# Softmax attention dealt over 64 gaps, with inverse sums and key halves moved by transfers

## The chip, the cores and the metric

The program runs on one core of a Trainium2 chip. The engines meant here are TensorE (PE; its weight loads are PEld), VectorE (DVE), ScalarE (ACT), GpSimd (POOL) and SyncE (SP), which issues transfers. The metric is device time in microseconds (us) of one execution of the whole program, as a median of several runs.

## The reference

A sequence of two blocks over x of 8 batches, 512 tokens, 256 channels: attention, feed-forward, attention, mixture of experts, each with a residual and a layer norm. Only the first attention is changed:

```python
b, n, dim = x.shape                      # 8, 512, 256
g = HEADS // KV_HEADS                    # 16 query heads, 4 key heads of 64
q = (x @ Wq).reshape(b, n, HEADS, DIM_HEAD).transpose(0, 2, 1, 3)
kv = (x @ Wkv).reshape(b, n, 2 * KV_HEADS, DIM_HEAD)
k = kv[:, :, :KV_HEADS].transpose(0, 2, 1, 3)
v = kv[:, :, KV_HEADS:].transpose(0, 2, 1, 3)
q = q * cos + _rotate_half(q) * sin
k = k * cos + _rotate_half(k) * sin
k = jnp.repeat(k, g, axis=1)
v = jnp.repeat(v, g, axis=1)
dots = jnp.einsum('bhid,bhjd->bhij', q, k) * SCALE
attn = jax.nn.softmax(dots, axis=-1)
out = jnp.einsum('bhij,bhjd->bhid', attn, v)
out = out.transpose(0, 2, 1, 3).reshape(b, n, HEADS * DIM_HEAD)
return out @ Wo + bo                     # then x + this, and a layer norm
```

## The kernel before

`attention(..., softmax=True, "soft")` is the first of five stages that follow one another; each begins when the one before has ended. The same function, with other arguments, is the second attention (tiles `decay_...`). Its tiles begin with `soft_`.

A batch is one turn. Its 512 tokens are four tiles of 128. Letters name the steps, as the code's keys do. T turns x over (transposes through TensorE, L377). Q and KV project a token tile: 512 columns as six products of split parts (L110); there are eight Q units (two halves of the heads, four tiles) and four KV units. VectorE applies the rotation factors to a unit (ROT, L498) into `soft_rt`, of which there is one; GpSimd adds the halves (Y0, Y1, L649) and splits the sum in a high and a low part (HI, LO, L313, L315, L654). QT and KT turn the rotated rows over (L392), and ScalarE copies them to `soft_qs` and `soft_ks` (C, L598, L602). The key rows are stacked as high, low, high, so that KT gives two sets: high over low, and low over high.

For each head h and query tile t, S multiplies queries and both key sets into a PSUM bank (L405; four banks, one for each t). VectorE takes the negated maximum (M, L516), ScalarE the exponential with its sum (X, L612). P turns four 128x128 blocks of probabilities over (L416), and VectorE or ScalarE copies the result (E, L536, L619) for the product with the values, A (L434), done for a pair of heads, in 64 columns each. The sums become inverses (I, L529). R spreads the inverses of a pair over partitions by products with a unit matrix (L422), ScalarE copies that to `soft_rrep` (RC, L626), and O multiplies A's result with it (L547); GpSimd splits O (OH, OL, L660, L664). W is the output product of a token tile, 24 products (L110 with `soft_ath`, `soft_woh`). F adds the residual with the bias (L555; that sum is XB, L486), B and G take mean and variance, EPS and RSTD the inverse deviation on GpSimd, N the norm (L567), and SyncE stores (L347).

The order of each engine's instructions is a list that the function writes: `step_order` gives what one head contributes, `rows` and `aside` at which head the projections of a unit and its transposes stand. Steps in `is_ahead` (T, KV, half of Q, and what hangs on them) belong to the next batch; they run once before the loop, and then inside it. Every engine works through its list and waits on counts of the others' steps (`Steps.at`).

```python
step_order = "S0 S1 R I A0 P0 A1 P1 S2 S3 T A2 P2 A3 P3 O" if softmax else "S0 S1 S2 T S3 A0 A1 A2 A3 O"
rows = {("Q", 1): ((0, 2), (1, 3), (2, 4), (3, 5)), ("Q", 0): ((9, 11), (10, 12), (11, 13), (12, 14)), ("KV",): ((14, 16), (15, 17), (16, 18), (17, 19))}
misc = [k for k in pe_o if k[0] not in ("S", "P")]
bank = {k: n % MISC for n, k in enumerate(misc)}
```

The last two lines say that A, R, W, projections and transposes share two PSUM banks in turn (`soft_ps_m`); P has two of its own, S four.

## Time and profile before

| | us |
|---|---|
| runs: median (lowest to highest) | 3559.19 (3555.07 to 3559.93) |
| profiled execution, and its span | 3560.18, 3558.4 |
| TensorE busy, matrix products | 2985.4 (84%) |
| VectorE, ScalarE, GpSimd busy | 2041.3, 1368.9, 947.0 |

The profile follows one execution with the start and length of every instruction. A timeline row gives start, length, engine, line, operation, the tiles written and read, and how many were merged. Where a bracket ends a row, the engine was idle before it for that time, and the name behind the arrow ended the wait. Products on TensorE overlap, so the distance between starts tells what a step costs, and its length does not. The granted clock is a share of 2.4 GHz. Rows of the stretch view give, after window and length, the busy time of PE, PEld, DVE, ACT and POOL.

### The profile page before, as it was taken

What the parts mean: (1) busy time and instruction counts of PE and PEld (TensorE: products, weight loads), DVE (VectorE), ACT (ScalarE), POOL (GpSimd) and SP (SyncE); (2) the same over time, 40 slices, a digit from 0 to 9 for tenths busy, and PEclk for the clock granted to TensorE, in tenths of its full rate; (3) what the DMA queues carried; (4) which work ended last, traced back from release to release, by engine and by line L of the source; (5) the groups of instructions that cost most, each with busy time, mean ns of one, the idle gap of its engine ahead of it and who ended that gap; (6) DMA issues with size and microseconds to landing.
All of it is one profiled execution on the core that took longest, in us unless ns stands there. A gap on an engine that the chain in (4) does not pass through costs nothing. (4 is left out here: it accounts for less than half of the span.)

```text
span 3558.4 us, 63335 instructions
## 1 busy us (share of the span) xinstructions
PE 2985.4 (84%) x17594; PEld 2104.5 (59%) x17595; DVE 2041.3 (57%) x3946; ACT 1368.9 (38%) x2847; POOL 947.0 (27%) x1279
## 2 busy tenths in 40 slices
PE   5989898988989995885999999968888888628883
PEld 4566656666666664784777777754444444327772
DVE  3655555564656556773566666657666666444444
ACT  2545454453545451222222222214444444323332
POOL 3332333323333311112333333310111111122225
PEclk8999999999999997997999999988999999859996
DMA  1000000000000002102000000013222221051115
GB/s 46 1 14 1 14 1 14 2 13 14 1 14 1 7 1 79 35 30 98 13 12 12 12 12 12 6 50 76 62 63 66 59 59 53 15 184 60 59 59 182
DMA packets 104036, 134.45 MB, mean 38 GB/s; under 512 B 15994, under 2 KB 79634, under 8 KB 103186
## 3 DMA queue, kind: packets, MB, share of 16 engines
q1 hardware_dynamic: 92692, 108.76, 10.3%
q0 software_dynamic: 6912, 18.96, 1.4%
q10 hardware_dynamic: 4224, 4.19, 0.3%
q8 instruction: 101, 1.65, 0.2%
q14 instruction: 107, 0.88, 0.1%
HBM read 66.76 MB, written 36.80 MB: 29 GB/s over the span
## 5 line engine op out<-in xcount | busy, mean ns | idle before, releaser
L612 ACT ACTIVATE soft_probs<-soft_ps_s,soft_mx 128x512 f32<-128x512 f32 x512 | 348.5, 688 | 360.1 <-DVE soft_mx L516 343.3
L1330 DVE TENSOR_REDUCE mla_mx<-mla_ps_s 128x1 f32<-128x512 f32 x512 | 333.7, 685 | 198.0 <-PE mla_ps_s L1190 195.5
L1433 ACT ACTIVATE mla_pt<-mla_ps_t 128x512 f32<-128x512 f32 x512 | 291.8, 600 | 353.8 <-PE mla_ps_t L1202 346.7
L516 DVE TENSOR_REDUCE soft_mx<-soft_ps_s 128x1 f32<-128x512 f32 x512 | 328.3, 684 | 134.4 <-PE soft_ps_s L405 116.8
L416 PEld LDWEIGHTS soft_ps_p<-ident,soft_probs 128*128 128x128 f32 x2048 | 227.6, 143 | 259.3 <-ACT soft_probs L612 57.5
L416 PE MATMUL soft_ps_p<-ident,soft_probs 128*128 128x128 f32 x2048 | 317.0, 286 | 29.6 <-DVE soft_pt L536 23.1
L405 PE MATMUL soft_ps_s<-soft_ks,soft_qs 128*128 128x512 f32 x1024 | 306.8, 424 | 41.6 <-ACT soft_probs L612 30.4
L434 PE MATMUL soft_ps_m<-soft_pt,soft_v 128*64 128x512 f32 x1024 | 268.3, 610 | 1.3 <-DVE soft_v L505 1.3
L1190 PE MATMUL mla_ps_s<-mla_stack,mla_pad 128*128 128x512 f32 x512 | 229.4, 455 | 26.0 <-DVE mla_mx L1330 21.2
L536 DVE COPY soft_pt<-soft_ps_p 128x512 f32<-128x512 f32 x256 | 174.4, 681 | 104.7 <-PE soft_ps_p L416 103.9
L405 PEld LDWEIGHTS soft_ps_s<-soft_ks,soft_qs 128*128 128x128 f32 x1024 | 186.5, 197 | 75.8 <-ACT soft_probs L612 34.7
L1202 PE MATMUL mla_ps_t<-mla_shifted,mla_pad 128*128 128x512 f32 x512 | 219.2, 430 | 14.1 <-ACT mla_pt L1433 11.7
L407 PE MATMUL decay_ps_s<-decay_qs,decay_ks 128*128 128x512 f32 (+3 forms) x1024 | 195.0, 334 | 31.7 <-DVE decay_pt L523 30.9
L498 DVE TENSOR_TENSOR soft_rt<-soft_ps_m,soft_rope 128x1024 f32<-128x1024 f32 (+1 forms) x96 | 100.4, 1046 | 208.6 <-PE soft_ps_m L110 191.3
L619 ACT COPY soft_pt<-soft_ps_p 128x512 f32<-128x512 f32 x256 | 150.9, 589 | 174.6 <-PE soft_ps_p L416 173.6
L523 DVE TENSOR_TENSOR decay_pt<-decay_ps_s,decay_dec 128x512 f32<-128x512 f32 (+3 forms) x512 | 213.7, 482 | 5.3 <-PE decay_ps_s L407 5.3
L407 PEld LDWEIGHTS decay_ps_s<-decay_qs,decay_ks 128*128 128x128 f32 x1024 | 172.3, 198 | 64.8 <-DVE decay_pt L523 43.6
L649 POOL TENSOR_TENSOR soft_rt<-soft_rt 128x256 f32<-128x256 f32 (+1 forms) x192 | 122.2, 657 | 305.8 <-DVE soft_rt L498 305.7
L649 POOL TENSOR_TENSOR decay_rt<-decay_rt 128x256 f32<-128x256 f32 (+1 forms) x192 | 122.6, 660 | 302.8 <-DVE decay_rt L498 302.8
L1190 PEld LDWEIGHTS mla_ps_s<-mla_stack,mla_pad 128*128 128x128 f32 x512 | 100.8, 197 | 163.1 <-DVE mla_mx L1330 79.6
L498 DVE TENSOR_TENSOR decay_rt<-decay_ps_m,decay_rope 128x1024 f32<-128x1024 f32 (+1 forms) x96 | 100.5, 1047 | 126.0 <-POOL decay_st L654 101.3
L313 ACT CAST decay_st<-decay_rt 128x512 fp32r<-128x512 f32 x64 | 39.7, 620 | 334.2 <-POOL decay_rt L649 215.7
(335 smaller groups left out, 6758.7 us busy)
## 6 DMA issues: line engine op xcount, KB each, us to landing
mla_pad<-mla_stack SPq DMA_DIRECT2D x256, 64.0 KB, 2.0
moe_xt<-by_expert SPq DMA_DIRECT2D x72, 129.0 KB, 2.1
raw<-in_L_ffn_w SPq DMA_DIRECT2D x16, 512.0 KB, 8.2
mla_stack<-mla_yh SPq DMA_DIRECT2D x128, 64.0 KB, 2.1
soft_xc<-in_L_attn_x SPq DMA_DIRECT2D x8, 512.0 KB, 3.9
x<-soft_r SPq DMA_DIRECT2D x32, 128.0 KB, 2.1
ffn_xc<-x SPq DMA_DIRECT2D x8, 512.0 KB, 3.8
x<-ffn_outt SPq DMA_DIRECT2D x32, 128.0 KB, 1.7
```

Source lines behind the costliest of these rows:

```text
L405: last = nc.tensor.matmul(ps_s[:, t, :], qs[:, h, P * t:P * t + P], ks[:, n, g, :], start=(n == 0), stop=(n == 1))
L407: last = nc.tensor.matmul(ps_s[:, t, P * t:SEQ], ks[:, n, g, P * t:P * t + P], qs[:, h, P * t:SEQ], start=(n == 0), stop=(n == 1))
L416: last = nc.tensor.transpose(ps_p[:, c % 2, P * t:P * t + P], probs[:, h % 2, t, P * c:P * c + P], ident[:, :])
L434: last = nc.tensor.matmul(m[HD * s:HD * s + HD, first_q[c]:SEQ], v[:, 1, c, HD * g:HD * g + HD], weights_of(2 * p + s, c), start=(c == 0), ...
L516: op = vv.tensor_reduce(out=mx[:, h, t:t + 1], in_=ps_s[:, t, :], axis=AX.X, op=ALU.max, negate=True)
L523: op = vv.tensor_tensor(weights_of(h, t), ps_s[:, t, P * t:SEQ], dec[:, h, 0:SEQ - P * t], ALU.mult)
L612: op = nc.scalar.activation(probs[:, h % 2, t, :], ps_s[:, t, :], ACT.Exp, bias=mx[:, h, t:t + 1], scale=1.0, accum_out=rs[:, h, t:t + 1])
L649: op = nc.gpsimd.tensor_tensor(half(0, c), half(0, c), half(1, 1 - c), ALU.add)
L1190: last = nc.tensor.matmul(ps_s[:, (4 * t + s + 16 * a) % S_BANKS, :], pad[:, QUADS + a, s, P * t:P * t + P], stack[:, a, :], start=True, s ...
L1202: last = nc.tensor.matmul(ps_t[:, s % 2, :], pad[:, a, s, P * t:P * t + P], shifted[:, a, :], start=True, stop=True)
L1330: op = vv.tensor_reduce(out=mx[:, a, t, s:s + 1], in_=ps_s[:, (16 * a + 4 * t + s) % S_BANKS, :], axis=AX.X, op=ALU.max, negate=True)
L1433: op = nc.scalar.activation(pt[:, t % 2, s, :], ps_t[:, s % 2, :], ACT.Exp, scale=KPH ** -0.5)
```

## The change

The first attention gets a function of its own, `softmax_attention`. The second keeps `attention`. What is computed is the same.

- The work of a batch is dealt over 64 gaps, one for each head and query tile; `put(gap, engine, steps)` says where a step stands. S of gap n stands with P of five gaps earlier. What is put below gap 64 belongs to the next batch and runs once ahead of the loop.
- PSUM: three banks for S in turn, two for P, one for A, two for the rest.
- R and RC go. For a pair, SyncE stores the inverses of two heads to DRAM (`inverse`, RW), waits for that, and loads each row into 64 partitions of `rrep` (RR). O waits for the loads, A of the next pair for O.
- Keys are stacked as high and low alone (`kst`, one buffer per token tile). KT is one step per key head, in place of two per token tile; ScalarE copies one set, and SyncE copies its two halves, swapped, to the second (KD).
- VV (the copy of the values, now in two parts) and XB move from VectorE to GpSimd; XB's rows come by a second load of x (LB).
- W is two halves, four pairs each, in two gaps.
- Key and value weights load first. The semaphore `held` is one for all stages.

```diff
@@ attention
-        hold = gated_hold(sem("held"))
+        hold = gated_hold(const["held"])
...
+def softmax_attention(nc, const, x_in, x_out, inverse, w_q, w_kv, w_o, out_bias, rope_tab, name):
...
+        S_BANKS, RING = 3, 2
...
+        ps_s, ps_p, ps_a, ps_m = (ctx.enter_context(nc.psum_tensor(f"{name}_{n}", [P, banks, SEQ], F32))
+                                  for n, banks in (("ps_s", S_BANKS), ("ps_p", 2), ("ps_a", 1), ("ps_m", 2)))
...
+        ROUND, S0 = 4 * HEADS, 36
+        ENGINES = ("tensor", "vector", "scalar", "gpsimd", "sync")
+        gaps, ahead_keys = {}, {eng: set() for eng in ENGINES}
+        def put(at, eng, *keys):
+            assert 0 <= at < 2 * ROUND, (at, keys)
+            if at < ROUND:
+                ahead_keys[eng].update(keys)
+            gaps.setdefault((at % ROUND, eng), []).extend(keys)
+        turned = lambda u: [("QT",) + u[1:] + (b,) for b in range(2)]
+        attend = lambda p, c: S0 + 8 * p + (10, 12, 14, 15)[c]
+        for g in range(ROUND):
+            h, c = g // 4, g % 4
+            put(S0 + g + 5, "tensor", ("P", h, c))
+            put(S0 + g + 5, "scalar" if c % 2 else "vector", ("E", h, c))
+        for g in range(ROUND):
+            h, c = g // 4, g % 4
+            put(S0 + g, "tensor", ("S", h, c)); put(S0 + g, "vector", ("M", h, c))
+            if c == 3:
+                put(S0 + g + 2, "vector", ("I", h))
+        for p in range(PAIRS):
+            for c in range(TT):
+                put(attend(p, c), "tensor", ("A", p, c))
+            at = attend(p, TT - 1) + 1
+            put(at, "vector", ("O", p)); put(at, "gpsimd", ("OH", p), ("OL", p))
+            put(S0 + 8 * p + 10, "sync", ("RW", p), ("RR", p))
+        def project(at, u):
+            put(at, "tensor", u)
+            put(at + 1, "vector", ("ROT",) + u, *([("VC", u[1])] if u[0] == "KV" else []))
+            put(at + 1, "gpsimd", *((n,) + u for n in ("Y0", "Y1", "HI", "LO")))
+        def turn_over(at, key):
+            put(at, "tensor", key); put(at, "scalar", ("C",) + key)
+        for k in range(KD):
+            put(0, "tensor", ("T", k)); put(0, "vector", ("XH", k), ("XL", k))
+        for t, at in enumerate((2, 5, 8, 11)):
+            project(at, ("KV", t))
...
+        for g, at in enumerate((16, 20, 28, 40)):
+            turn_over(at, ("KT", g)); put(at + 1, "sync", ("KD", g))
...
+        put(31, "gpsimd", ("VV", 0)); put(46, "gpsimd", ("VV", 1))
+        put(63, "gpsimd", ("XB",)); put(63, "sync", ("LB",))
+        for t, at in enumerate((48, 50, 53, 55)):
+            at += ROUND
+            put(at, "tensor", ("W", t, 0)); put(at + 1, "tensor", ("W", t, 1))
+            put(at + 2, "vector", ("F", t), ("B", t), ("G", t)); put(at + 2, "gpsimd", ("EPS", t), ("RSTD", t))
+            put(at + 4, "vector", ("N", t)); put(at + 4, "sync", ("ST", t))
+        put(ROUND + 2, "sync", ("LX",))
+        for g in range(ROUND):
+            h, c = g // 4, g % 4
+            put(S0 + g, "scalar", ("X", h, c))
...
+        s_bank = lambda n: 1 if n == ROUND - 1 else n % S_BANKS
+        def bank_before(j, n):
+            for m in range(n - 1, -1, -1):
+                if s_bank(m) == s_bank(n):
+                    return (j, "X", m // 4, m % 4)
+            m = max(m for m in range(ROUND) if s_bank(m) == s_bank(n))
+            return (shift(j, -1), "X", m // 4, m % 4)
...
+                    elif kind == "KD":
+                        g = key[1]
+                        hold(sp, *act_s.at(own(i, key), "C", "KT", g))
+                        for b in range(2):
+                            to, at = slice(HD * b, HD * b + HD), slice(HD - HD * b, 2 * HD - HD * b)
+                            sp.dma_start(ks[to, 1, g, :].bitcast(F32), ks[at, 0, g, :].bitcast(F32)).then_inc(swapped[g], 16)
+                    elif kind == "RW":
+                        j, p = own(i, key), key[1]
+                        hold(sp, *dve_s.at(j, "I", 2 * p + 1))
+                        hold(sp, *(dve_s.at(j, "O", p - 1) if p else dve_s.at(shift(j, -1), "O", PAIRS - 1)))
+                        sp.dma_start(inverse.rearrange("s (t p) -> p s t", p=P), ri[:, 2 * p:2 * p + 2, :], allow_slow_non_contiguous=True).then_inc(inverse_out, 16)
+                    elif kind == "RR":
+                        j, p = own(i, key), key[1]
+                        hold(sp, inverse_out, 128 * j[0] + (128 * j[1] + 16 * p + 16))
+                        for s in range(2):
+                            sp.dma_start(rrep[HD * s:HD * s + HD, :], inverse[s].partition_broadcast(HD)).then_inc(inverse_in, 16)
...
+                        elif kind == "KT":
+                            at = 2 * HD * key[1]
+                            pe.wait_ge(*pool_s.at(j, "LO", "KV", TT - 1))
+                            for t in range(TT):
+                                last = nc.tensor.transpose(m[:, P * t:P * t + P], kst[:, t, at:at + 2 * HD], ident[:, :])
+                        elif kind == "S":
+                            h, t = key[1:]
+                            g, n = h // GRP, 4 * h + t
+                            if h % HH == 0 and t == 0:
+                                pe.wait_ge(*act_s.at(j, "C", "QT", h // HH, TT - 1, 1))
+                            if h % GRP == 0 and t == 0:
+                                pe.wait_ge(*act_s.at(j, "C", "KT", g))
+                                pe.wait_ge(swapped[g], 32 * j[0] + (32 * j[1] + 32))
+                            pe.wait_ge(*act_s.at(*bank_before(j, n)))
+                            for b in range(2):
+                                last = nc.tensor.matmul(ps_s[:, s_bank(n), :], qs[:, h, P * t:P * t + P], ks[:, b, g, :], start=(b == 0), stop=(b == 1))
...
+                        elif kind == "A":
+                            p, c = key[1:]
+                            g = 2 * p // GRP
+                            if c == 0:
+                                pe.wait_ge(*pool_s.at(j, "VV", g // 3))
+                                pe.wait_ge(*(dve_s.at(j, "O", p - 1) if p else dve_s.at(shift(j, -1), "O", PAIRS - 1)))
+                            pe.wait_ge(*(act_s if c % 2 else dve_s).at(j, "E", 2 * p + 1, c))
+                            for s in range(2):
+                                last = nc.tensor.matmul(ps_a[HD * s:HD * s + HD, 0, :], v[:, 1, c, HD * g:HD * g + HD],
+                                                        weights_of(2 * p + s, c), start=(c == 0), stop=(c == TT - 1))
+                        elif kind == "W":
+                            t, part = key[1:]
+                            tok = slice(P * t, P * t + P)
+                            pe.wait_ge(weights_split, 3)
+                            pe.wait_ge(*pool_s.at(j, "OL", PAIRS - 1 if part else PAIRS // 2 - 1))
+                            for p in range(4 * part, 4 * part + 4):
+                                for n, (a, b) in enumerate(((ath, woh), (ath, wol), (atl, woh))):
+                                    last = nc.tensor.matmul(m[:, 0:D], a[:, p, tok], b[:, p, :], start=(p == 0 and n == 0), stop=(p == PAIRS - 1 and n == 2))
+                        last.then_inc(pe_s.sem(key), 1)
...
+                        elif kind == "O":
+                            p = key[1]
+                            dve.wait_ge(*pe_s.at(j, "A", p, TT - 1))
+                            dve.wait_ge(inverse_in, 256 * j[0] + (256 * j[1] + 32 * p + 32))
+                            dve.wait_ge(*(pool_s.at(j, "OL", p - 1) if p else pool_s.at(shift(j, -1), "OL", PAIRS - 1)))
+                            op = vv.tensor_tensor(ot[:, :], ps_a[:, 0, :], rrep[:, :], ALU.mult)
...
+                        elif kind == "VV":
+                            part = slice(0, 3 * HD) if key[1] == 0 else slice(3 * HD, KVW)
+                            hold(pool, *pe_s.at(shift(j, -1), "A", PAIRS - 1 if key[1] else PAIRS - 3, TT - 1))
+                            hold(pool, *dve_s.at(j, "VC", TT - 1))
+                            op = nc.gpsimd.tensor_copy(v[:, 1, :, part], v[:, 0, :, part])
+                        elif kind == "XB":
+                            hold(pool, xb_loaded, 16 * j[0] + (16 * j[1] + 16))
+                            hold(pool, bias_in, 16)
+                            op = nc.gpsimd.tensor_tensor(xb[:, :, :], xb[:, :, :], bias[:, :].unsqueeze(1).broadcast_to([P, TT, D]), ALU.add)
...
-        attention(nc, const, a["L0_attn_x"], x1, a["L0_attn_Wq"], a["L0_attn_Wkv"], a["L0_attn_Wo"], a["L0_attn_bo"], a["rope0"], None, True, "soft")
+        inverse = nc.dram_tensor("inverse", [2, SEQ], F32, kind="Internal").ap()
+        softmax_attention(nc, const, a["L0_attn_x"], x1, inverse, a["L0_attn_Wq"], a["L0_attn_Wkv"], a["L0_attn_Wo"], a["L0_attn_bo"], a["rope0"], "soft")
```


On TensorE, one pair of heads in the loop of before (soft_ri holds the inverses, soft_pt the turned probabilities):

```order
L405 MATMUL soft_ps_s<-soft_ks,soft_qs 128x512 x2
L402 REGISTER_ALU
L405 MATMUL soft_ps_s<-soft_ks,soft_qs 128x512 x2
L371 REGISTER_ALU
L419 REGISTER_ALU
L422 MATMUL soft_ps_m<-ident,soft_ri 64x128 x8
L371 REGISTER_ALU
L434 MATMUL soft_ps_m<-soft_pt,soft_v 64x512 x2
L411 REGISTER_ALU
L414 REGISTER_ALU
L416 MATMUL soft_ps_p<-ident,soft_probs 128x128 x4
L434 MATMUL soft_ps_m<-soft_pt,soft_v 64x512 x2
```

On TensorE, three gaps in the loop of the changed kernel, up to a key and value projection:

```order
L961 MATMUL soft_ps_p<-ident,soft_probs 128x128 x4
L950 REGISTER_ALU
L952 MATMUL soft_ps_s<-soft_ks,soft_qs 128x512 x2
L959 REGISTER_ALU
L961 MATMUL soft_ps_p<-ident,soft_probs 128x128 x4
L952 MATMUL soft_ps_s<-soft_ks,soft_qs 128x512 x2
L970 MATMUL soft_ps_a<-soft_pt,soft_v 64x512 x2
L959 REGISTER_ALU
L961 MATMUL soft_ps_p<-ident,soft_probs 128x128 x4
L950 REGISTER_ALU
L952 MATMUL soft_ps_s<-soft_ks,soft_qs 128x512 x2
L970 MATMUL soft_ps_a<-soft_pt,soft_v 64x512 x2
```

The products with soft_ri are gone; S comes singly, with a P ahead of it, and A writes soft_ps_a.

On SyncE, the start of the loop of before, which issues a load and four stores:

```order
L328 DMA soft_xc<-in_L_attn_x 128x4x256
L41 ISA
L347 ISA
L347 DMA x<-soft_r 128x256
L41 REGISTER_ALU
L347 ISA
L347 DMA x<-soft_r 128x256
```

On SyncE, the start of the loop of the changed kernel (soft_ks holds both key sets):

```order
L851 DMA soft_xc<-in_L_attn_x 128x4x256
L41 ISA
L41 REGISTER_ALU
L865 DMA inverse<-soft_ri 128x8x1
L41 ISA
L870 DMA soft_rrep<-inverse 64x512 x2
L41 REGISTER_ALU x2
L865 DMA inverse<-soft_ri 128x8x1
L41 REGISTER_ALU
L870 DMA soft_rrep<-inverse 64x512 x2
L41 ISA
L860 DMA soft_ks<-soft_ks 64x512 x2
```

Ahead of the stores, SyncE now stands in line for the inverses and the key halves.

## Rows read from the trace of the kernel before

**Rows 1.** Tile view of soft_xb: form, count, ns min/median/max, first to last start (us).

```profile
L486 DVE TENSOR_TENSOR soft_xb<-soft_xc,soft_bias x8: 1218/1218/1476, 61.1 to 1210.7; 128x1024 f32<-128x1024 f32 x8
```

**Rows 2.** Tile view of soft_r: same columns.

```profile
L347 SPq DMA_DIRECT2D x<-soft_r x32: 332/333/382, 219.7 to 1345.4; - x32
```

**Rows 3.** Stretch view: window, length, busy us by engine, granted clock, DMA share, GB/s.

```profile
393.80:398.80 5.00, 0.01 (x1) 0.00 (x0) 1.92 (x4) 0.83 (x3) 0.00 (x0) 0.77 0.45 136
398.80:402.50 3.70, 3.69 (x12) 2.74 (x13) 3.57 (x7) 2.97 (x9) 1.40 (x2) 0.50 0.01 2
402.50:545.00 142.50, 134.82 (x833) 88.13 (x832) 79.78 (x136) 74.20 (x180) 50.23 (x64) 1.00 0.00 1
```

**Rows 4.** Timeline, TensorE, two heads: start, us, operation, count.

```profile
604.47 1.20 PE L392 MATMUL soft_ps_m<-ident,soft_st 128*128 128x128 f32 x8
605.43 1.17 PE L405 MATMUL soft_ps_s<-soft_ks,soft_qs 128*128 128x512 f32 x4
606.43 1.03 PE L416 MATMUL soft_ps_p<-ident,soft_probs 128*128 128x128 f32 x8
607.23 1.18 PE L405 MATMUL soft_ps_s<-soft_ks,soft_qs 128*128 128x512 f32 x4
...
610.55 1.09 PE L422 MATMUL soft_ps_m<-ident,soft_ri 128*64 128x128 f32 x16
611.47 1.03 PE L434 MATMUL soft_ps_m<-soft_pt,soft_v 128*64 128x512 f32 x4
...
614.44 1.18 PE L405 MATMUL soft_ps_s<-soft_ks,soft_qs 128*128 128x512 f32 x4
615.54 1.08 PE L434 MATMUL soft_ps_m<-soft_pt,soft_v 128*64 128x512 f32 x4
616.55 0.66 PE L416 MATMUL soft_ps_p<-ident,soft_probs 128*128 128x128 f32 x4
```

**Rows 5.** Timeline, TensorE, a query projection.

```profile
404.71 0.48 PE L110 MATMUL soft_ps_m<-soft_wqh,soft_xth 128*128 128x512 f32 x1
...
406.17 1.07 PE L405 MATMUL soft_ps_s<-soft_ks,soft_qs 128*128 128x512 f32 x4
```

**Rows 6.** Timeline, TensorE, output product of one token tile.

```profile
537.86 0.28 PE L110 MATMUL soft_ps_m<-soft_woh,soft_ath 128*128 128x256 f32 x1
...
540.73 0.60 PE L392 MATMUL soft_ps_m<-ident,soft_st 128*128 128x128 f32 x4
```

**Rows 7.** Timeline, TensorE, first scores of the next batch.

```profile
398.80 2.07 PE L405 MATMUL soft_ps_s<-soft_ks,soft_qs 128*128 128x512 f32 x4 [4.99 <-ACT soft_probs L612]
...
402.50 1.58 PE L405 MATMUL soft_ps_s<-soft_ks,soft_qs 128*128 128x512 f32 x4
```

**Rows 8.** Groups of instructions, one batch: count, busy us, mean ns, idle before.

```profile
L612 ACT ACTIVATE soft_probs<-soft_ps_s,soft_mx 128x512 f32<-128x512 f32 x64 | 43.6, 688 | 49.1 <-DVE soft_mx L516 46.8 <-PE soft_ps_p L416 2.3
L516 DVE TENSOR_REDUCE soft_mx<-soft_ps_s 128x1 f32<-128x512 f32 x64 | 41.0, 684 | 17.7 <-PE soft_ps_s L405 14.6 <-issue 3.1
...
L536 DVE COPY soft_pt<-soft_ps_p 128x512 f32<-128x512 f32 x32 | 21.8, 681 | 12.7 <-PE soft_ps_p L416 12.5
```

**Rows 9.** Timeline, VectorE, rotations of the first batch.

```profile
21.71 1.23 DVE L498 TENSOR_TENSOR soft_rt<-soft_ps_m,soft_rope 128x1024 f32<-128x1024 f32 x1 [3.08 <-PE soft_ps_m L110]
26.96 1.23 DVE L498 TENSOR_TENSOR soft_rt<-soft_ps_m,soft_rope 128x1024 f32<-128x1024 f32 x1 [4.03 <-POOL soft_st L654]
...
55.63 0.69 DVE L498 TENSOR_TENSOR soft_rt<-soft_ps_m,soft_rope 128x512 f32<-128x512 f32 x1 [3.56 <-PE soft_ps_m L110]
...
59.27 0.69 DVE L498 TENSOR_TENSOR soft_rt<-soft_ps_m,soft_rope 128x512 f32<-128x512 f32 x1 [2.62 <-POOL soft_st L654]
```

**Rows 10.** Timeline, TensorE, first scores of the program.

```profile
66.76 3.78 PE L405 MATMUL soft_ps_s<-soft_ks,soft_qs 128*128 128x512 f32 x8 [0.76 <-ACT soft_ks L602]
```

**Rows 11.** Issues of transfers: operation, count, KB each, median us to landing.

```profile
x<-soft_r SPq DMA_DIRECT2D x32, 128.0 KB, 2.1
...
moe_w1l<-answers SPq DMA_DIRECT2D x8, 512.0 KB, 9.1
```

More of the change, by code:

```diff
@@ L1012, in latent_attention @@
         scattered = sem("scattered")
-        hold = gated_hold(sem("held"))
+        hold = gated_hold(const["held"])
         ROT, LEAD, ROUND = 30, 20, 16 * QUADS
@@ L1561, in sparse_experts @@
         stored, h_biased = sem("stored"), sem("h_biased")
-        hold = gated_hold(sem("held"))
+        hold = gated_hold(const["held"])
         pieces = PIECES
@@ L1869, in constants @@
     ready = ctx.enter_context(nc.semaphore("constants_ready"))
+    held = ctx.enter_context(nc.semaphore("held"))
     with nc.Block() as block:
@@ L1879, in _ @@
             pool.wait_ge(ready, 2)
-    return {"ident": ident, "minus_half": minus_half}
+    return {"ident": ident, "minus_half": minus_half, "held": held}
 def build(nc, a, out):
```

336 lines of the change are left out of this document (335 added, 1 removed).

## The prediction

> **What bounds the kernel now.** I read the views in this order: the tile view for how often a step comes, the stretch view for who is busy, the timeline of TensorE for what a step costs, the groups for the other engines. The bias addition is issued once per batch; its eight starts run from 61.1 to 1210.7 us [rows 1], so a batch takes (1210.7 - 61.1) / 7 = 164.2 us. The last store of the softmax attention is issued at 1345.4 us [rows 2]: 61.1 us of head, seven rounds, 134.7 us for the last one. Nothing behind 1345.4 us is touched except the name of one semaphore.
>
> In the long part of a batch TensorE is busy 134.82 of 142.50 us at full clock, VectorE 79.78, ScalarE 74.20, GpSimd 50.23 [rows 3]. So TensorE is the engine to account for, but its spans overlap, so I price it by starts. Two heads show this [rows 4]: four score products (two steps S) and eight transposes of probabilities (two steps P) take 605.43 to 607.23, 1.80 us, so 0.90 us for one S with one P; of it S is 0.50 (605.43 to 606.43, halved) and P 0.40. Two S and one value product A go from 614.44 to 616.55, 2.11 us, so A costs 2.11 - 1.00 = 1.11. The spreading of the inverse sums (16 small products) holds the engine from 610.55 to 611.47, 0.92. Eight transposes of rotated rows go from 604.47 to 605.43: 0.48 for four. A projection of one unit is 1.46 (404.71 to 406.17) [rows 5], the output product of a token tile 2.87 (537.86 to 540.73) [rows 6].
>
> One batch before, in these prices: 64 x 0.90 = 57.6 (S and P), 32 x 1.11 = 35.5 (A), 12 x 1.46 = 17.5 (projections), 26 x 0.48 = 12.5 (2 of x, 16 of queries, 8 of keys), 4 x 2.87 = 11.5, 8 x 0.92 = 7.4 (spreading). Sum 142.0. The batch takes 164.2, so 22.2 us are waits and cold clock. A third of that has one place: behind the four output products TensorE waits 4.99 us for an exponential [rows 7], and the next four score products with eight transposes take 398.80 to 402.50, 3.70 us instead of 1.80, at a granted clock of 0.50 [rows 3, 7]: the engine had stood idle for 5 us, the grant fell to 1.2 GHz and rose to 2.4 GHz again after it. That is 6.9 us. The other 15.3 are in the order of the steps: S and P come in twos, P of a head starts right behind two S, and waits for exponentials and copies that have just begun.
>
> **The change part by part.** *Work that goes.* The spreading leaves TensorE (7.4 us a batch) and ScalarE (eight copies); four of eight key transposes go (4 x 0.48 = 1.9). TensorE's floor becomes 142.0 - 9.3 = 132.7 us. The copy of the values and the addition of the bias move from VectorE to GpSimd; both gain or lose nothing on the path, since GpSimd is busy 50 of 142 us [rows 3].
>
> *Order.* A batch has 64 gaps; each has one P (of five gaps earlier), one S, and in half of them one A; projections, transposes and output halves are dealt over the gaps, so that the next batch begins inside this one. Mean time of a gap at the floor: 132.7 / 64 = 2.07 us. New waits and how far their answer is: S waits for the exponential three gaps back (three banks in place of four); A for the product with the inverse of the pair before, two gaps back (one bank of its own); P of a head's first block for the exponential two gaps back. The last is the tightest. From the start of a gap to that exponential: P 0.40, S 0.50, then on VectorE the copy 0.681 and the maximum 0.684, then the exponential 0.688 [rows 8], 2.95 us less what P and the copy overlap, plus the passing of semaphores: about 2.5 to 3. Two gaps with one A in them give 2 x 0.90 + 1.11 = 2.91 us. So it is balanced; where a copy of transposed queries stands ahead of the exponential on ScalarE, or a rotation of 1.23 [rows 9] on VectorE, the engine waits up to 1 us. Bounds: nothing (the floor), and 22.2 us (all waits of before stay). I take 0.5 us at each of 16 heads, 8 us: nearer to the floor, because the boundary of batches with its 6.9 us goes and pairs of steps no longer meet. Period 140.7 us.
>
> *The inverse by transfers.* Per pair: SyncE writes 1,024 numbers to DRAM, waits, and issues two loads that repeat a row over 64 partitions; VectorE's product waits for them. The nearest row for either is a store of 128 KB, 2.1 us from issue to landing; the slowest is a load of 512 KB in a full queue, 9.1 us [rows 11]. Issues are 0.33 us each [rows 2]. The cover is seven gaps, 7 x 140.7 / 64 = 15.4 us. The chain is 2 x 2.1 + 3 x 0.33 = 5.2 us at least, 2 x 9.1 + 1.0 = 19.2 at most. I take 7.5 (the write at twice the store's 2.1, being in single numbers): hidden, cost nothing. Queued behind VectorE's wait would be all maxima and copies; behind SyncE's, the stores and the swap of key halves, each with three or more gaps to spare. The trace has no transfer in single numbers. The Trainium skill speaks against this form: DMA: Bandwidth & Descriptors, section "Rules for kernel authors", says that a strided last dimension becomes one descriptor per element and should be rearranged; from its section "Measured (HBM→SBUF, 128 partitions, SWDGE, issued from GpSimd)" (about 10.5 ns a packet) 64 per engine would be an estimated 0.7 us on top of the fixed part, and the sum would stay. The case in which that advice decides is the third rival.
>
> *Key halves by transfer.* Two more transfers per key head replace the second set of copies; the earliest use is 16 gaps later, 35 us: hidden from any row here.
>
> *Both ends.* First scores start at 66.76 us now [rows 10]. In the new order keys and values come first (a unit every 59.27 - 55.63 = 3.64 us) and four query units after (26.96 - 21.71 = 5.25 us each) [rows 9]; the first rotation can start at about 16 us, so 16 + 4 x 3.64 + 4 x 5.25 = 51.6, and some 3 us to the first score: 55. Up to the loop 28 gaps of batch 0 follow: 28 S (14.0), 23 P (9.2), 9 A (10.0), 4 projections (5.8), 9 transposes (4.3), 43 us, and 4 for rotations that run through one buffer: the loop starts at 102. The last round has 36 S, 41 P, 23 A and the output products: 18.0 + 16.4 + 25.5 + 11.5 = 71.4, and 4 of waits, and 12 for the tail (last inverse, split, last norm): 88.
>
> *Sum.* 102 + 7 x 140.7 + 88 = 1174.9 us against 1345.4: 170.5 us less. The profiled execution took 3560.18 us (its span of 3558.4 and 1.8 around it); 3560.2 - 170.5 = 3389.7. The median of the runs is 1.0 us below the profiled one: 3389.
>
> **The rivals.** *No waits at all:* 7 x 8 + 4 us less, 3329. For it: every answer is two gaps away or more. Against it: VectorE and ScalarE execute in order, and the 2.91 us stand against a chain of the same length.
>
> *The waits stay as they are, in other places:* 22.2 in place of 8 us, 7 x 14.2 + 7 = 106 more, 3495. For it: three banks in place of four, one bank for A, and a maximum that now stands behind a copy in every second gap. Against it: the boundary's 6.9 us cannot stay, as output halves and scores alternate.
>
> *Slower: the round trip through DRAM decides.* It does from 15.4 + 170.5 / 64 = 18.1 us on (64 pairs in all). With both transfers at the 9.1 us of the slowest row, 19.2 us, VectorE waits 3.8 us per pair, 243 us, and the kernel takes 3632. For it: 1,024 single numbers and a write that must land before the loads begin. Against it: little else is under way then, and even twice my 7.5 us would fit.
>
> *The change does less than it says:* rotations through one buffer on GpSimd hold TensorE in program order (they cost the 5.25 us per unit at the head). Twelve units at 5.25 and 3.64 us are 57 us a batch, under 140.7, but two query units stand two gaps apart (2 x 0.90 + 1.46 + 1.11 = 4.4 us). If each of eight query units cost 1 us: 56 more, 3445.
>
> **How the numbers follow.** My forecast (3345 to 3430 of itself) has 0.62, no waits 0.12, all waits 0.13, rotations 0.09, round trip 0.04. Range 3325 to 3475: it takes in the floor, the rotations and most of the way to all waits; what lies outside is about 2 in 10. No change is within 0.2%, 7 us, about what a measurement tells apart. All cases but the round trip are far faster: faster 0.95; same 0.01; slower 0.04, the round trip.
>
> **What would show it.** Right: the loop's step of one per batch about 141 us; no 16-product groups; TensorE without a 5 us gap and at clock 1.00 inside the loop; VectorE's product with the inverse never waiting for a transfer; first scores near 55 us. Wrong: that product released by the load of the inverses (round trip); TensorE idle ahead of P for exponentials over 0.5 us a head (all waits); rotations released by GpSimd inside the loop (rotations); a period under 135 (no waits). A change behind the softmax attention would make the whole account wrong.

## The result and the profile after

The changed kernel takes 3501.52 us (median of 8 runs, 3497.68 to 3505.23) against 3559.01 of the kernel before (8 runs): a ratio of 0.9838, 95% interval 0.9827 to 0.9849. It is faster, by 57.5 us. The forecast was 170 us less, 3389, with a range that ended at 3475; a third of the expected gain came.

The page of the changed kernel: span, TensorE's busy time, and two DMA queues (packets, MB, share of 16 engines).

```profile
span 3511.6 us, 61388 instructions
...
PE 2904.2 (83%) x16442; PEld 2018.8 (57%) x16443; DVE 2022.7 (58%) x3930; ACT 1333.3 (38%) x2751; POOL 963.3 (27%) x1303
...
q1 hardware_dynamic: 178836, 138.40, 14.5%
...
q14 instruction: 103, 0.84, 0.3%
```

The profiled execution took 3513.42 us, 12 above the median of its runs. Two rows of TensorE's timeline (the transposes of x, first step of a loop round, in the first and the seventh round) and one of the tile view of soft_r:

```profile
116.81 1.09 PE L919 MATMUL soft_ps_m<-ident,soft_xc 128*128 128x128 f32 x8
...
1049.74 1.54 PE L919 MATMUL soft_ps_m<-ident,soft_xc 128*128 128x128 f32 x6
...
L874 SPq DMA_DIRECT2D x<-soft_r x32: 332/364/378, 236.2 to 1309.0; - x32
```

A round takes (1049.74 - 116.81) / 6 = 155.5 us; by the same steps the kernel before took 163.7 (its bias additions gave 164.2 [rows 1]; those of the changed kernel, 114.3 to 1211.4, give 156.7, the figure that the expectations below use). The loop begins at 116.8, where 102 was forecast; the last store is issued at 1309.0 (1345.4 before [rows 2]), so the last round takes 1309.0 - 116.8 - 7 x 155.5 = 103.7, where 88 was forecast. So of the 134 us between 1174.9 and 1309.0 the seven rounds hold 7 x (155.5 - 140.7) = 103.6, the head 14.8 and the last round 15.7.

Two places of a round show where its 14.8 us are. The first is the end of a batch. Timeline of GpSimd, VectorE and TensorE there (in brackets the idle time before a row, and what ended it):

```profile
542.27 0.57 POOL L1187 TENSOR_TENSOR soft_rstd<-soft_vare,minus_half 128x1 f32<-128x1 f32 x1 [0.34 <-POOL soft_vare L1182]
...
560.14 0.61 POOL L1174 CAST soft_ath<-soft_ot 128x512 fp32r<-128x512 f32 x1 [17.30 <-PE soft_ps_m L979]
...
562.72 0.57 POOL L1187 TENSOR_TENSOR soft_rstd<-soft_vare,minus_half 128x1 f32<-128x1 f32 x1 [0.34 <-POOL soft_vare L1182]
...
563.33 0.41 DVE L1078 TENSOR_SCALAR soft_r<-soft_r,soft_mv,soft_rstd 128x256 f32<-128x256 f32 x1 [11.14 <-POOL soft_rstd L1187]
...
559.69 0.28 PE L979 MATMUL soft_ps_m<-soft_woh,soft_atl 128*128 128x256 f32 x1
...
565.88 1.11 PE L961 MATMUL soft_ps_p<-ident,soft_probs 128*128 128x128 f32 x4 [5.91 <-ACT soft_probs L1120]
...
566.64 1.20 PE L952 MATMUL soft_ps_s<-soft_ks,soft_qs 128*128 128x512 f32 x2
```

GpSimd waits 17.30 us to split the first attention pair of the next batch (L1174, step OH of pair 0): one buffer holds the pairs, and the last output product of the old batch (L979) must have read it. Behind that split stand, in GpSimd's order, the inverse deviations of the old batch (L1187), and VectorE's norm (L1078) waits 11.14 us for one. Behind the norm stand maxima, so ScalarE's exponentials are late, and TensorE, which had issued its last output product at 559.69, stands 5.91 us. Its next two steps take 1.11 and 1.20 us, where the same steps take 0.60 and 0.71 at full clock: the stretch view has a granted clock of 0.50 there, the lower of the two levels (1.2 GHz in place of 2.4), after the idle time, and 0.97 over a whole round:

```profile
565.80:568.50 2.70, 2.62 (x11) 2.33 (x12) 2.26 (x6) 1.21 (x3) 0.79 (x2) 0.50 0.01 3
...
396.00:552.00 156.00, 140.01 (x773) 89.95 (x772) 89.00 (x157) 75.57 (x183) 55.97 (x75) 0.97 0.14 31
```

The second is the jump back of the loops (SyncE's queue stands first):

```profile
422.92 0.38 SPq L865 DMA_DIRECT2D inverse<-soft_ri  x1
...
433.48 1.79 SPq L870 DMA_DIRECT2D soft_rrep<-inverse  x2
...
432.77 0.59 ACT L1127 COPY soft_pt<-soft_ps_p 128x512 f32<-128x512 f32 x1 [5.79 <-issue]
...
433.36 0.69 DVE L1042 TENSOR_REDUCE soft_mx<-soft_ps_s 128x1 f32<-128x512 f32 x1 [7.19 <-ACT soft_pt L1127]
...
428.44 0.71 PE L952 MATMUL soft_ps_s<-soft_ks,soft_qs 128*128 128x512 f32 x2
...
433.40 1.12 PE L961 MATMUL soft_ps_p<-ident,soft_probs 128*128 128x128 f32 x4 [4.26 <-ACT soft_pt L1127]
```

ScalarE does nothing for 5.79 us, and the profile finds nothing that it waited for ("issue"). VectorE starts its first step of the round, a maximum, at 433.36. The profile puts this wait of 7.19 us down to ScalarE's copy, but by the code the maximum needs an exponential of the batch before and scores (L952) that were done at 429.15; so VectorE, too, stands still without a reason that the profile shows. TensorE starts its next step at 433.40, behind ScalarE's copy. In the same stretch SyncE waits for the write of a pair's inverses: issued at 422.92, it has landed at 433.48, when the loads are issued. The view of the transfers has the write's small packets between 423.5 and 424.6, and from there to 433.2 nothing but two packets of the queue that the page names instruction; I read them as code (packets, MB, share of 16 engines, of these two windows):

```profile
q1 hardware_dynamic: 1040, 0.00, 42.6%
...
q14 instruction: 2, 0.02, 4.7%
```

4.7% of 16 engines over 8.6 us are 6.5 us, 3.2 us for each packet of code. The groups of waits over the whole run (total us, times, longest):

```profile
SPq L42 <- DMA inverse<-soft_ri: 604.9, 61, 11.5
...
POOL soft_ath L1174 <- PE soft_ps_m L979: 119.6, 7, 17.3
...
DVE soft_r L1078 <- POOL soft_rstd L1187: 83.2, 11, 11.2
...
DVE soft_ot L1058 <- DMA soft_rrep<-inverse: 60.4, 29, 11.0
...
ACT soft_pt L1127 <- issue: 28.1, 5, 5.9
...
DVE soft_mx L1042 <- ACT soft_pt L1127: 28.7, 4, 7.4
...
POOL soft_xb L1168 <- DMA soft_xb<-in_L_attn_x: 110.3, 7, 16.2
```

SyncE stands 604.9 / 61 = 9.9 us behind each of these writes; I had taken 4.2. VectorE's product waits for the loads in 29 of 64 pairs, 60.4 us.

### The profile page after: what moved, and what is told of

Its sections match the earlier page's. It is cut to its first block and busy times, and to the rows that moved or that the text cites. A ratio compares the mean times of both kernels' runs of the same rounds, so it can differ in the third digit from the quotient of the medians.

```text
span 3511.6 us, 61388 instructions
## 1 busy us (share of the span) xinstructions
PE 2904.2 (83%) x16442; PEld 2018.8 (57%) x16443; DVE 2022.7 (58%) x3930; ACT 1333.3 (38%) x2751; POOL 963.3 (27%) x1303
## 5 line engine op out<-in xcount | busy, mean ns | idle before, releaser
L1042 DVE TENSOR_REDUCE soft_mx<-soft_ps_s 128x1 f32<-128x512 f32 x512 | 345.2, 681 | 242.0 <-PE soft_ps_s L952 200.9
L961 PE MATMUL soft_ps_p<-ident,soft_probs 128*128 128x128 f32 x2048 | 327.0, 284 | 70.9 <-ACT soft_probs L1120 49.9
L952 PE MATMUL soft_ps_s<-soft_ks,soft_qs 128*128 128x512 f32 x1024 | 374.7, 448 | 0.0
L961 PEld LDWEIGHTS soft_ps_p<-ident,soft_probs 128*128 128x128 f32 x2048 | 246.0, 145 | 193.7 <-DVE soft_mx L1042 97.0
L970 PE MATMUL soft_ps_a<-soft_pt,soft_v 128*64 128x512 f32 x1024 | 285.4, 637 | 40.4 <-DVE soft_ri L1046 20.3
L407 PE MATMUL decay_ps_s<-decay_qs,decay_ks 128*128 128x512 f32 (+3 forms) x1024 | 193.3, 331 | 29.7 <-DVE decay_pt L523 28.7
L498 DVE TENSOR_TENSOR decay_rt<-decay_ps_m,decay_rope 128x1024 f32<-128x1024 f32 (+1 forms) x96 | 100.5, 1046 | 125.2 <-POOL decay_st L654 104.0
L952 PEld LDWEIGHTS soft_ps_s<-soft_ks,soft_qs 128*128 128x128 f32 x1024 | 161.3, 198 | 0.3
L1725 PE MATMUL mla_ps_a<-mla_pt,mla_v 128*32 128x512 f32 x1024 | 148.6, 655 | 6.2 <-ACT mla_pt L1947 5.5
```

The source lines that it names most:

```text
L407: last = nc.tensor.matmul(ps_s[:, t, P * t:SEQ], ks[:, n, g, P * t:P * t + P], qs[:, h, P * t:SEQ], start=(n == 0), stop=(n == 1))
L952: last = nc.tensor.matmul(ps_s[:, s_bank(n), :], qs[:, h, P * t:P * t + P], ks[:, b, g, :], start=(b == 0), stop=(b == 1))
L961: last = nc.tensor.transpose(ps_p[:, c % 2, P * t:P * t + P], probs[:, h % 2, t, P * c:P * c + P], ident[:, :])
L970: last = nc.tensor.matmul(ps_a[HD * s:HD * s + HD, 0, :], v[:, 1, c, HD * g:HD * g + HD], weights_of(2 * p + s, c), start=(c == 0), stop=( ...
L1042: op = vv.tensor_reduce(out=mx[:, h, t:t + 1], in_=ps_s[:, s_bank(4 * h + t), :], axis=AX.X, op=ALU.max, negate=True)
```

## Experiments

All times are medians; each is compared with the 3501.5 of the changed kernel, or with the kernel that it changes. The kernel before, run beside each, lay between 3558.2 and 3559.4. The runs of one kernel spread over 8 to 17 us, so a difference of some 8 us or less is not clear of that.

**The split of pair 0 behind the last norm.**

```diff
-            put(at, "vector", ("O", p)); put(at, "gpsimd", ("OH", p), ("OL", p))
+            put(at, "vector", ("O", p)); put(at if p else at + 6, "gpsimd", ("OH", p), ("OL", p))
```

> Edit: GpSimd's two steps that split the first attention pair of a batch stand behind the last normalisation step of the batch before (gap 58 in place of 52). Theory A (the batch's end is held on GpSimd: the copy of pair 0 waits 17 us for the last output product, and the inverse deviations queue behind it, so VectorE, ScalarE and TensorE wait too): the 17.3 us wait goes, VectorE's norm no longer waits 11 us, the period falls from 156.7 by about 8 us to 148 to 150, the kernel by 55 to 65 us to about 3440. Rival B (copies, maxima and exponentials are simply balanced with TensorE, and whichever wait is removed comes back at the next step): within 15 us of the changed kernel, 3487 to 3502. Rival C (only the cold clock after the stall counts): 15 to 25 us.

Measured: 3443.96 us, 57.6 less (ratio to the kernel before 0.9666, 0.965 to 0.9683); a round takes 146.4. GpSimd no longer waits for the output product, and VectorE's norm waits 5.2 us in the whole run in place of 83.2. Theory A holds, B and C do not. What is left (waits, as above):

```profile
DVE soft_ot L1058 <- DMA soft_rrep<-inverse: 33.6, 19, 9.8
...
ACT soft_pt L1127 <- issue: 25.6, 5, 5.6
```

**ScalarE without a jump back.** In `turns`, for ScalarE alone:

```diff
-    with eng.Fori(0, BATCH - 1) as i:
+    for i in range(BATCH - 1):
         run_steps((i, 0), order)
```

> Edit: the seven rounds of ScalarE's loop in the softmax attention written out one after the other, so that ScalarE has no jump back there; the other engines keep their loops. Theory A (ScalarE stands still for 5.8 us after each jump back, with nothing to wait for, and TensorE loses some 5 to 6 us of it a batch): no idle 5.8 us without a releaser at the start of a round, period 156.7 to about 151, kernel 30 to 40 us less, about 3465. Rival B (the stall belongs to the start of a round, not to the jump: some operand or transfer that the trace does not show): the stall stays, within 7 us of 3501. Rival C (the jumps of the other engines cost the same and were hidden behind ScalarE's): half of it, 10 to 20 us.

Measured: 3493.95 us, 7.6 less; the profiled execution was 16 us faster than that, with 151.1 us a round. ScalarE's stall is gone. VectorE, which still jumps, stands as long as it did in the changed kernel (28.7 us in four times there, put down to ScalarE's copy), now without a releaser, 31.6 us in five times:

```profile
DVE soft_mx L1046 <- issue: 31.6, 5, 7.2
```

**Both.**

> Edit: both of the first two, the split of pair 0 behind the last norm and ScalarE's rounds written out. Theory A (two stalls of a batch, apart from each other): the gains add, 85 to 105 us, about 3400 to 3415, period near 143. Rival B (the two are one stall, as the late exponentials of one round's end meet the next jump): no more than the larger of the two alone. Rival C (with both gone the write of the inverses, 9.9 us each, takes over): TensorE's waits for VectorE's product with the inverse grow, gains of 60 to 80 us.

Measured: 3455.89, 12 more than the split alone. The same wait of VectorE is there, and a round takes 146.1 us in the profiled execution, as with the split alone. By the number this is theory B (no more than the larger of the two), but not by its reason: the stalls are not one, the second is still there on VectorE, so the gain of the second edit did not come.

```profile
DVE soft_mx L1046 <- issue: 33.7, 5, 7.4
```

**No jump back on any compute engine** (with the split; the same edit for all four).

> Edit: the split of pair 0 behind the last norm, and the rounds of all four compute engines (TensorE, VectorE, ScalarE, GpSimd) written out, so that none of them jumps back in the softmax attention. With ScalarE alone written out the time fell by only 7.6 us, and the stall of some 6 us at the start of a round then stood on VectorE, without a releaser. Theory A (each engine pays for its own jump, at the same moment, so the gain comes only when all are gone): no idle time without a releaser at the start of a round, 30 to 40 us under the 3444 of the split alone, 3405 to 3415. Rival B (what a jump back costs, straight code costs as well, spread over the round): within 10 us of 3444.

Measured: 3429.52, 14.4 under the split alone, between A and B. No engine has idle time without a releaser at a round's start any more, and a round takes 143.6 us (146.4 with the split alone), but the 30 us did not come: something else is late as soon as the jump is not.

**The write in 128 rows of 32 bytes** (the inverses are in the wrong order then).

```diff
-   inverse.rearrange("s (t p) -> p s t", p=P), ri[:, 2 * p:2 * p + 2, :], allow_slow_non_contiguous=True
+   inverse.rearrange("s (q r) -> (s q) r", r=2 * TT), ri[:, 2 * p:2 * p + 2, :].rearrange("p h t -> p (h t)")
```

> Edit: the write of a pair's inverses puts the 8 numbers of a partition behind one another in DRAM (128 rows of 32 bytes in place of 1,024 single numbers); their order there is then not the one that the loads need, so this kernel leaves the right spreading of the inverses out. Theory A (the write takes 9.9 us because of its 1,024 single numbers): SyncE's wait for it falls to 2 to 4 us a pair, and VectorE's waits for the loads (60.4 us in 29 times) all but go; time 3485 to 3500, 0 to 15 us less, as TensorE was mostly covered. Rival B (the price is that of any store and its notice, however many pieces): the wait stays above 8 us and the time within 4 us. Rival C (the transfers of single numbers are the main loss, each late product holding copies and maxima behind it): 40 us or more, under 3460.

Measured: 3435.36, 66.2 less; SyncE's wait falls to 72.8 / 64 = 1.1 us a pair. Rival C: I had taken this for a small loss, and it is as large as the split's.

```profile
SPq L42 <- DMA inverse<-soft_ri: 72.8, 64, 2.8
```

**The write in 256 pieces, with the right order.** The token tile comes last in DRAM, and VectorE reads the loaded row with a step:

```diff
-   inverse.rearrange("s (t p) -> p s t", p=P), ri[:, 2 * p:2 * p + 2, :], allow_slow_non_contiguous=True
+   inverse.rearrange("s (p t) -> p s t", p=P), ri[:, 2 * p:2 * p + 2, :]
...
-   op = vv.tensor_tensor(ot[:, :], ps_a[:, 0, :], rrep[:, :], ALU.mult)
+   op = vv.tensor_tensor(ot[:, :].rearrange("p (t n) -> p t n", t=TT), ps_a[:, 0, :].rearrange("p (t n) -> p t n", t=TT),
+                         rrep[:, :].rearrange("p (n t) -> p t n", t=TT), ALU.mult)
```

> Edit: the changed kernel with another order of the inverses in DRAM (token tile last), so that the write consists of 256 pieces of 16 bytes in place of 1,024 of 4; the loads are as before, and VectorE's product reads the inverses with a step of 16 bytes. All of the computation is done. Theory A (the pieces of the write are the price, as with 128 pieces of 32 bytes, where the wait for it fell from 9.9 to 1.1 us a pair and the kernel to 3435): wait 1 to 3 us, 3432 to 3445. Rival B (the gain of that kernel came with its wrong inverses, or the step of 16 bytes makes VectorE's product dear): 3460 to 3500, product over 1 us. Rival C (256 pieces still cost half): wait 3 to 6 us, 3445 to 3465.

Measured: 3440.36, 61.2 less; theory A. The wait is 106.0 / 64 = 1.7 us a pair. VectorE's product takes 1069 ns in place of 691, as rival B feared, and that is hidden.

```profile
SPq L42 <- DMA inverse<-soft_ri: 106.0, 64, 3.0
...
L1058 DVE TENSOR_TENSOR soft_ot<-soft_ps_a,soft_rrep x64: 1047/1069/1117, 95.4 to 1217.8; 128x512 f32<-128x512 f32 x64
```

**Split and 256 pieces together.**

> Edit: the split of pair 0 behind the last norm and the write in 256 pieces, together. Theory A (two losses apart from each other, 57.6 us and about 66 us): they add, 3375 to 3390. Rival B (both removed waits lie before the same exponentials, and the second removes little more than the first): 3415 to 3440. Rival C (partly): 3390 to 3415.

Measured: 3376.33 us (3372.62 to 3383.74), ratio to the kernel before 0.9494 (0.9477 to 0.9511). Theory A: 125.2 less, where the two alone gave 57.6 and 61.2. TensorE's timeline, the last store, ScalarE's first copy after a jump:

```profile
113.93 1.09 PE L919 MATMUL soft_ps_m<-ident,soft_xc 128*128 128x128 f32 x8
...
954.60 1.09 PE L919 MATMUL soft_ps_m<-ident,soft_xc 128*128 128x128 f32 x8
...
L874 SPq DMA_DIRECT2D x<-soft_r x32: 332/363/520, 227.8 to 1176.4; - x32
...
395.58 0.59 ACT L1128 COPY soft_pt<-soft_ps_p 128x512 f32<-128x512 f32 x1 [2.34 <-PE soft_ps_s L952]
```

A round takes (954.60 - 113.93) / 6 = 140.1 us: the forecast had 140.7. The idle time at the jump is 2.34 in place of 5.79 us. The profile names TensorE's scores as what ended it; in the next version, without jumps, the same copy follows with no idle time (at 389.91). On the page the instruction queue moves the same 103 packets as in the changed kernel, in a share of 0.1% where that had 0.3%. At this jump (393.3 to 393.6) two of them take 16.9% of 16 engines over 0.3 us, 0.4 us each in place of 3.2. And in a whole round the clock stays at 1.00:

```profile
q14 instruction: 103, 0.84, 0.1%
...
q14 instruction: 2, 0.02, 16.9%
...
394.00:535.00 141.00, 135.21 (x774) 87.80 (x773) 92.03 (x156) 75.18 (x180) 56.09 (x75) 1.00 0.13 33
```

**The same without any jump back.**

> Edit: as the one with the split and the write in 256 pieces, and the rounds of the four compute engines written out. Theory A (the jump back costs some 5 us a batch whatever the transfers do): 30 to 35 us under the split with 256 pieces, some 3350. Rival B (the jump was dear because the fetch of the code ran beside 1,024 pieces of transfer; without these 10 to 20 us remain): 3360 to 3375. Rival C (nothing is left to gain): within 7 us of it.

Measured: 3376.72, rival C by the time. In the profiled executions the first attention does get shorter, by what rival B allowed: a round takes 138.5 us, and the last store is issued at 1165.6 against 1176.4. The part behind it, which no edit touches, took 8.7 us longer there (2203.2 against 2194.5; see the open points).

**One more write of single numbers, at the jump.** It writes 4 KB of the bias to a spare place; no compute engine waits for it.

```diff
+        put(61, "sync", ("JW",))
...
+   sp.dma_start(spare.rearrange("s (t p) -> p s t", p=P), bias[:, 0:2 * TT].rearrange("p (s t) -> p s t", s=2), allow_slow_non_contiguous=True).then_inc(spare_out, 16)
```

> Edit: the kernel with the split and the write in 256 pieces (3376 us), with one more transfer per batch: 1,024 single numbers of the bias go to a spare place in DRAM, issued from gap 61 on, just ahead of the jump back of the loops (eight such transfers in all, for which no compute engine waits). Theory A (a write of single numbers holds up what the engines fetch after their jump, so the stall of 2.3 us there becomes 5 to 6 again): 20 to 35 us more, 3396 to 3411, with idle time without a releaser, or for an engine that has it, at the start of a round. Rival B (the jump costs what it costs, and only waits for the inverses matter): at most the delay of one pair's transfers, which have some 8 us to spare: within 8 us of 3376.

> Edit: the same additional transfer, issued from gap 29 on, in the middle of a batch, ahead of another pair's inverses. Theory A (the harm is at the jump): within 8 us of 3376. Rival B (a write of single numbers slows everything beside it, or the pair whose transfers queue behind it is late): the same 20 to 35 us more as with the transfer at the jump.

> Edit: the additional transfer at gap 61 in 256 pieces of 16 bytes, the same 4 KB. Theory A (the number of pieces is what holds up the fetch): within 8 us of 3376. Rival B (any transfer at this place does): 15 us or more above it.

Measured: 3410.6 at the jump (34.3 more than 3376.3), 3384.1 in mid batch (7.8 more), 3382.7 in 256 pieces at the jump (6.4 more). Each lies in the range of its theory A, but the second and third differences are within the spread. Timeline of the first, at a jump:

```profile
392.00 0.38 SPq L878 DMA_DIRECT2D spare<-soft_bias  x1
...
394.17 0.38 SPq L868 DMA_DIRECT2D inverse<-soft_ri  x1
...
403.41 1.10 SPq L873 DMA_DIRECT2D soft_rrep<-inverse  x2
...
404.11 0.58 ACT L1137 COPY soft_pt<-soft_ps_p 128x512 f32<-128x512 f32 x1 [6.29 <-issue]
...
403.93 0.69 DVE L1051 TENSOR_REDUCE soft_mx<-soft_ps_s 128x1 f32<-128x512 f32 x1 [6.92 <-issue]
```

ScalarE and VectorE stand 6.29 and 6.92 us without a releaser, until both writes have landed. From 395.4 to 401.0 the view of the transfers has no packet at all, and the first two of the instruction queue come between 401.0 and 402.5: the code is late here, its packets are not long (the queue's share on the page is 0.1%). But SyncE too stood there until 403.41, which in mid batch it did not (its longest wait there was 3.5 us): there the next write of inverses is issued 12.6 us or more behind the additional one, which has landed after 8.4 to 10.1, and at the jump 2.2 us behind it. So the run in mid batch leaves out the queue behind the write as well as the jump, and does not tell the two apart. One more run does:

> Edit: the additional write of 1,024 single numbers at gap 61 again, now in the kernel whose four compute engines have no loop (split, 256 pieces, rounds written out, 3377 us). With loops that write cost 34 us, but it did two things: engines stood idle without a releaser after the jump back until it had landed, and the inverses queued behind it came late, so SyncE issued the loads and stores behind them late. Theory A (the code fetched after a jump waits for the write): without jumps at most 8 us more, under 3385. Rival B (SyncE's late issues are the loss, at GpSimd's bias addition and at the loads of the inverses): the same 25 to 35 us more, 3402 to 3412, with VectorE waiting for the loads or for GpSimd's rows. Both in part: 3385 to 3402.

Measured: 3395.95, 19.2 over the 3376.7 without the additional write. Both in part: of 34 us about 15 go with the jump, and 19 stay without one (by the last store of the profiled executions 30.2 and 17.5). Their way can be read (SyncE, GpSimd, VectorE):

```profile
388.82 0.38 SPq L882 DMA_DIRECT2D spare<-soft_bias  x1
...
391.16 0.38 SPq L872 DMA_DIRECT2D inverse<-soft_ri  x1
...
400.71 1.12 SPq L877 DMA_DIRECT2D soft_rrep<-inverse  x2
...
402.17 0.38 SPq L861 DMA_DIRECT2D soft_xb<-in_L_attn_x  x1
...
406.45 2.37 POOL L1182 TENSOR_TENSOR soft_xb<-soft_xb,soft_bias 128x1024 f32<-128x1024 f32 x1 [13.98 <-DMA soft_xb<-in_L_attn_x]
...
408.78 0.88 POOL L1162 TENSOR_TENSOR soft_rt<-soft_rt 128x128 f32<-128x128 f32 x2
...
411.38 0.69 DVE L1042 TENSOR_TENSOR soft_rt<-soft_ps_m,soft_rope 128x512 f32<-128x512 f32 x1 [4.04 <-POOL soft_kst L1173]
```

SyncE issues the load of x for the bias only at 402.17, behind the loads of the inverses that waited for the write. GpSimd's bias addition starts at 406.45, behind 13.98 us of waiting; the first rotation of the new batch's keys stands behind it (408.78), and VectorE waits 4.04 us for GpSimd to be done with the only rotation buffer.

## Why the prediction was wrong

Two stalls that the sum had at nothing, GpSimd's split and the write of the inverses, hold 125.2 us; without them the kernel takes 3376.3, where 3389 was forecast.

*Right as a sum: the period without the two stalls.* With both taken away a round takes 140.1 us, where 132.7 + 8.0 = 140.7 was forecast. The floor is near: over these six rounds TensorE is busy 808.39 of 840.67 us (the first two numbers behind the window), 134.7 us a round, 2.0 over the floor.

```profile
113.93:954.60 840.67, 808.39 (x4611) 524.30 (x4609) 551.60 (x935) 450.52 (x1080) 334.32 (x449) 1.00 0.13 34
```

The 8 us are right in part by luck. TensorE stands 5.4 us a round, and not at each head for exponentials: P waits for these 3.2 us in all six rounds together, a value product for a copy 9.5, an output product for VectorE's residual 7.0, transposes for GpSimd's rows 4.7. "No waits at all" falls with the 140.1, and the rotations' price of 8 us a batch with the 4.7 us in six rounds.

*Wrong: "New waits ... 8 us a batch".* The waits of a round are 155.5 - 132.7 = 22.8 us, as many as before (22.2); the rival in which they "stay as they are, in other places" gave 3495 us, and its number was close, though its reason was not: three banks and one bank for A are still there in the version with 140.1. And the boundary's 6.9 us, of which I wrote that they "cannot stay", were back at the same place with another cause. I listed the waits that TensorE's new steps have, and of GpSimd's steps only its busy time. The step that decides stands there: the split of pair 0, at gap 52, waits for the output product at gap 56, and the deviations of the old batch stand between. The code shows it: one line of the wait (pair 0 alone), and the order. It costs 155.5 - 146.4 = 9.1 us a round and 57.6 us in all. That was the error: the sum has no term for it, and the one sentence on GpSimd, that the two steps moved there gain or lose nothing as it is busy 50 of 142 us [rows 3], looks at the engine's busy time alone. A free engine that waits in order holds up what is queued behind it.

*Mis-sized: "The inverse by transfers", 7.5 us.* The write alone takes 9.9, where I had taken 4.2, twice a store of 128 KB [rows 11]. With 0.38 and 1.79 of issues and 3.2 to the landing (the median of the 128 loads) the chain is about 15, nearly all of the cover of 15.4. And that cover is a mean over 64 gaps: in the last round, which has no projections, VectorE waits 22.5 us for the loads in five pairs, and the round takes 103.7 us, against 83.6 with the 256 pieces alone. It was inside the bounds (5.2 to 19.2), below the 18.1 that I gave as the point from which it decides; it cost 61.2 us all the same, since that point counted VectorE's wait alone. What I wrote of the rest ("behind SyncE's, the stores and the swap of key halves, each with three or more gaps to spare") left out the load of x for the bias, the first of SyncE's steps whose user has a queue behind it, and the code that engines fetch. The slower side did not come: even with these the kernel is 57.5 us faster.

SyncE's wait is 9.9 us for 1,024 single numbers, 1.7 for 256 pieces and 1.1 for 128. The Trainium skill's rule (DMA: Bandwidth & Descriptors, "Rules for kernel authors") is to rearrange a strided last dimension, since it becomes one descriptor per element; the runs agree. The estimate of 0.7 us that I had drawn from another section of that page of the Trainium skill ("Measured (HBM→SBUF, 128 partitions, SWDGE, issued from GpSimd)") agrees with the packets alone, recorded between 423.8 and 424.6. My 4.2 us for the whole write stand against the 9 us from there to the notice at 433.48: I had weighed the rule by the packets, and the time comes behind them. What happens in it no view shows.

At the jump ScalarE stands 2.3 us, and 5.8 beside the write. The Trainium skill (Runtime: NRT & Kernel Launch, section "Instruction fetch mechanics") says that a taken branch out of the current window must first fetch the code by DMA, and that kernels prefer full unrolling for it where possible. The traces agree with the first in that packets of code come during the stall; the second is worth 14.4 us beside the long write (3429.5 against 3444.0) and nothing in the medians once the write is short (3376.7 and 3376.3).

*Wrong: both ends.* The first scores start at 58.0 (55 forecast), the loop at 116.8 (102): TensorE is idle in between for 4.37 and 2.28 us ahead of transposes that wait for GpSimd's rotated rows, and 1.17 and 2.10 us ahead of value products that wait for VectorE; I had put 4 us there, for rotations alone. These are 9.9 us, 5.9 too few; another 6 us of the stretch are not broken down. With both stalls removed the head stays at 113.9 and the last round falls to 1176.4 - 113.9 - 7 x 140.1 = 81.8 (88 forecast), most of it by the shorter write (the split alone leaves 100.7). That kernel's last store, 1176.4 against 1174.9, is so near by luck: 11.9 too few in the head cancel 6.2 too many in the last round and 4.2 in the seven rounds.

*Open.* In the profiled executions the part behind the last store, in which no instruction changed, takes 2213.0 us before, 2202.6 after and 2194.5 in the best version. I forecast no change there. The stretch view has the same 10,298 matrix products in each, for which TensorE is busy 1778.0, 1767.7 and 1756.1 us, while VectorE's busy time stays within 2 us; so what moves is TensorE's speed (granted clock 0.91, 0.91 and 0.92). Why the grant differs the runs do not tell; over all versions this part takes 2194.5 to 2213.0 us, and the best version has the shortest of all. It is part of why the medians fell by more than the last store did (57.5 against 36.4); the other part is that the profiled execution was 12 us above its median. And 15 us of the additional write go with the jump in the difference of two pairs of kernels; that the fetch of the code is what waits is read from the idle time and from the packets of code, which are long in one kernel and late in the other; no run changes the fetch alone.

## What to carry to other kernels

For each step that moves, list what is queued behind it on its own engine and what that wait is for, on the idle engines first: one early step of the next batch that needs the last step of this one holds the end of this batch. Price a transfer by its pieces and not by its bytes, and count all that the issuing queue holds back while it waits. When a wait removed gives nothing, look which other engine stands still in the same stretch for a reason of its own, and remove both.

## What the runs showed of the hardware

A write of 1,024 numbers of 4 bytes took 9.9 us to its notice, the same 4 KB in 256 pieces 1.7 and in 128 pieces 1.1. Of the 10.6 us from the issue of one such write to the loads behind it, its packets fill 0.8 us at most; nearly all the rest comes behind them. Beside such a write engines that had jumped back stood some 5 to 6 us a jump with nothing to wait for (28.1 us in five on ScalarE, 35.2 in six on VectorE with the additional write). With the write in 256 pieces ScalarE stood 2.3 at the jump shown, and the round's code was the same. Two packets of code took 3.2 us each beside the write, and 0.4 without it. And VectorE's product of 128x512 numbers took 1069 ns where one operand was read with a step of 16 bytes, 691 ns without.
